# An early gelu of one scratch column, ahead of two copies, in a 24-step transformer kernel

### What does this kernel compute?

```python
def attn_layer(x, Wqkv, qs, ksc, Wo):
    ...                                   # q, k: l2norm, scale, rotary
    sim = jnp.einsum('bhwie,bhwje->bhwij', bq, bk2) * QK_SCALE
    sim = jnp.where(mask, -jnp.finfo(sim.dtype).max, sim)
    attn = jax.nn.softmax(sim, -1)
    out = jnp.einsum('bhwij,bhwje->bhwie', attn, bv2)
    ...
    return out @ Wo

def ffn_layer(x, g, bln, W1, b1, W2, b2):
    xn = (x - mu) / jnp.sqrt(var + 1e-05) * g + bln
    hg = xn @ W1 + b1
    a, gate = jnp.split(hg, 2, -1)
    return a * jax.nn.gelu(gate, approximate=False) @ W2 + b2

for i in range(DEPTH):
    x = attn_layer(shift_tokens(x), ...) + x
    x = ffn_layer(shift_tokens(x), ...) + x
```

### What does the change do?

One more ScalarE instruction in each slot that has a gelu, into a column of its own of a scratch tile, which gets more columns:

```diff
-        warm = sb("warm", [P, STEPS + 3])
+        warm = sb("warm", [P, 2 * STEPS + 3])
...
+            def warm_gelu(n):
+                if not valid(n):
+                    return
+
+                nc.scalar.activation(warm[:, STEPS + 2 + n:STEPS + 3 + n], warm[:, 0:1], ACT.Gelu)
+
...
                 causal_mixed(s - 1)
                 causal_exp(s)
                 next_weights_high(s - 1)
+                warm_gelu(s - 3)
                 probabilities_out(s - 2, 0)
                 probabilities_out(s - 2, 1)
                 gelu(s - 3, 0)
...
-            nc.scalar.activation(warm[:, STEPS + 2:STEPS + 3], warm[:, 0:1], ACT.Silu)
+            nc.scalar.activation(warm[:, 2 * STEPS + 2:2 * STEPS + 3], warm[:, 0:1], ACT.Silu)
```

### What does the profiler show before the change?

The page is one execution under the profiler, slowest core; times in us unless marked ns, Lnnn a source line. Parts: engine busy times, 40 slices in busy tenths (PEclk is TensorE's granted clock), DMA queues, the critical chain, the costliest instruction groups (busy, mean ns, idle before and its releaser), DMA issues.

```text
span 493.9 us, 19888 instructions; the slowest of 8 cores (486.9 to 493.9 us)
## 1 busy us (share of the span) xinstructions
PE 442.1 (90%) x8230; PEld 361.3 (73%) x8230; DVE 411.9 (83%) x859; ACT 338.6 (69%) x607; POOL 321.8 (65%) x204
## 2 busy tenths in 40 slices
PE   5376899989999999999989999999999999999974
PEld 4255677768877777877768777877877788887763
DVE  3677899976999999999996999999999989894424
ACT  2344487765777778787775777687786777867644
POOL 3877596683786696696685596696687669453100
PEclk9997999986999999999997999999999999999996
DMA  6806134233242244124223133234223112211200
GB/s 153 195 2 127 27 89 113 66 75 87 57 110 78 72 104 109 46 79 119 61 73 89 51 93 99 69 85 110 66 57 100 49 48 71 78 36 37 65 1 21
DMA packets 32328, 37.84 MB, mean 77 GB/s; under 512 B 5232, under 2 KB 23024, under 8 KB 32240
## 3 DMA queue, kind: packets, MB, share of 16 engines
q1 hardware_dynamic: 32240, 36.58, 29.2%
HBM read 18.21 MB, written 0.26 MB: 37 GB/s over the span
## 4 chain that ended last, share of the span: by engine, by line
PE 62%; DVE 12%; ACT 11%; issue 10%; POOL 2%; DMA 1%; SPq 1%; ACTq 0%; DVEq 0%; POOLq 0%
PE ring L1082 26%; PE pj L1082 14%; PE sc L1082 9%; PE ring L1115 7%; PE ring L1154 5%; ACT L649 3%; DVE e L873 3%; DVE gate L938 2%; ACT gate L649 2%; ACT pT L580 1%; DMA qsc_sb<-qsc_dram 1%; DVE xs L949 1%; PE ring L1225 1%; ACT kT L580 1%; DVE norm_v L827 1%
## 5 line engine op out<-in xcount | busy, mean ns | idle before, releaser
L505 POOL TENSOR_TENSOR t<-t,norm_r 128x1024 f32<-128x1024 f32 x48 | 90.4, 1904 | 113.7 <-DVE norm_r L798 113.7
L496 POOL TENSOR_TENSOR t<-t 128x1024 f32<-128x1024 f32 x48 | 112.6, 2367 | 3.4 <-DVE t L325 3.4
L815 DVE TENSOR_TENSOR t<-pj,rot 128x512 f32<-128x512 f32 x96 | 66.1, 689 | 20.6 <-ACT sq L575 17.2
L575 ACT ACTIVATE sq<-pj 128x512 f32<-128x512 f32 x96 | 57.4, 597 | 33.3 <-PE pj L1082 32.9
L1082 PEld LDWEIGHTS ring<-pT,v 64*64 64x64 f32 x2304 | 54.1, 138 | 20.2 <-issue 18.1
L1082 PE MATMUL ring<-pT,v 64*64 64x32 f32 x2304 | 62.7, 225 | 5.1 <-issue 4.9
L1082 PE MATMUL pj<-w_hi,xs_hi 128*128 128x512 f32 x96 | 46.6, 485 | 21.3 <-DVE xs_lo L955 17.0
L325 DVE TENSOR_TENSOR t<-pj,rot 128x512 f32<-128x512 f32 x96 | 65.4, 681 | 0.0
L827 DVE TENSOR_REDUCE norm_v<-sq 128x32 f32<-128x2048 f32 x24 | 54.6, 2277 | 0.0
L515 POOL TENSOR_TENSOR pn<-e,den 128x1024 f32<-128x1024 f32 x24 | 45.7, 1904 | 12.1 <-DVE den L891 12.1
L1082 PE MATMUL ring<-pT,v_sb 64*64 64x32 f32 x768 | 53.0, 223 | 0.1
(11 more groups left out here) (119 smaller groups left out, 1010.7 us busy)
## 6 DMA issues: line engine op xcount, KB each, us to landing
v<-v_sb SPq DMA_DIRECT2D x96, 128.0 KB, 2.4
wst<-wqkv_dram SPq DMA_DIRECT2D x66, 128.0 KB, 2.6
v<-v_sb SPq DMA_DIRECT2D x84, 64.0 KB, 2.0
wo_sb<-wo_dram SPq DMA_DIRECT2D x24, 128.0 KB, 2.8
wf_sb<-wf_dram SPq DMA_DIRECT2D x18, 134.5 KB, 2.9
wf_sb<-wf_dram SPq DMA_DIRECT2D x6, 134.0 KB, 3.0
qsc_sb<-qsc_dram SPq DMA_DIRECT2D x6, 128.0 KB, 4.1
v<-wqkv_dram SPq DMA_DIRECT2D x6, 128.0 KB, 4.6
```

Source lines behind the costliest of these rows:

```text
L496: nc.gpsimd.tensor_tensor(v, v, t2[:, g, :], ALU.add).then_inc(joined.sem, 1)
L505: nc.gpsimd.tensor_tensor(v, v, norm_r[:, n % NORMS, g * H:g * H + H].unsqueeze(2).to_broadcast([P, H, D]), ALU.mult).then_inc(normed.sem, 1)
L575: nc.scalar.activation(sq[:, c // 2, h:h + 512], pj[c % 2][:], ACT.Square).then_inc(squared.sem, 1)
L815: nc.vector.tensor_tensor(t1[:, n % 2, g, h:h + 512].rearrange("p (h d) -> p h d", h=heads), bank[:].rearrange("p (h d) -> p h d", h=heads ...
```

### How long did it take before?

| | |
|---|---|
| time, median of 3 runs | 491.35 us (491.33 to 491.85) |
| span of the profiled execution, slowest core | 493.9 us |
| TensorE matmul busy | 442.1 us, 90% |
| VectorE busy | 411.9 us, 83% |
| ScalarE busy | 338.6 us, 69% |
| GpSimd busy | 321.8 us, 65% |
| ScalarE table loads at the gelu, each | 1.283 us, 24 times |
| chain that ended last: PE, issue, DVE, ACT | 62%, 10%, 12%, 11% |

### Faster or slower?

The edit cost 0.54% of the run time.

The change makes the kernel slower: the median is 495.11 us where the kernel before, run beside it, has 492.31 us. The ratio is 1.0054, with a 95% interval of 1.003 to 1.0077, which is 1.5 to 3.8 us. (In some executions the cores of one die get a lower clock and the time is some per cent longer; ratios here are formed without them, so they differ a little from the quotient of the medians.)

A forecast was written before the change was run, and what follows sets the result against it. The prediction took TensorE, busy 90% of the span, to bound the kernel. Its terms summed to a loss of 0.6 + 0.7 + 1.1 - 0.6 = 1.8 us, and it forecast 492.9 us, with a range of 490.6 to 494.4 us.

The forecast's parts named there:

- Some 20 steps are worth 0: Usual steps: the moved load loses nothing, and the product with the gate starts at the same time, so worth 0.
- VectorE is held until w_lo ends: Usual step, VectorE's 128x32 maximum: takes 1.75 us instead of 0.17, held until GpSimd's w_lo ends at 297.26 us.
- The strongest other way: Usual steps: gate product follows the gelu, TensorE gains 0.26 us in some 18 steps; 488.3 us; faster by over 0.2%: 0.10.
- 0.6, 0.7 and 1.1 us in three steps: Last steps with a causal exp: the load pushes pT by 1.48 us, and TensorE waits these times for it.
- 0.56 given back in the last step: Last step, without pT: the load runs in ScalarE's 0.75 us wait, which gives 0.56 us back.
- The sum: Whole kernel: three waits for pT less the time given back, 0.6 + 0.7 + 1.1 - 0.6 = 1.8 us lost.

### Why was the prediction wrong, and what of it was right?

The kernel became slower by 0.54% (interval 0.30 to 0.77%), 495.11 us against 492.31 us. The main cause: in the slots that have a causal exp, the table load for the gelu now stands between that exp and the copies of the transposed probabilities, and TensorE, which used to find pT ready, waits 0.68, 0.79 and 1.46 us for it, 2.9 us in all; 0.64 us come back at the last gelu. With the early gelu kept in the last four steps alone the same three waits are there (to 0.01 us), those steps take 62.1 us instead of 59.3 us, and the ratio is 1.0042 (1.0008 to 1.0076); with it kept in the 20 usual steps alone the waits are gone and the ratio is 0.9965 (0.9923 to 1.0008).

The step of the prediction that failed is the size of its sum: it put the three waits less the time given back at 1.8 us, and the last four steps lost 3.1 us. The third wait was 1.46 us where 1.1 us was forecast, and the base to which the sum was added was 1.0 us too low. The mechanism was right.

- **"Some 20 steps are worth 0."** Right. The usual steps (3, 4, 5) last 17.84, 17.84 and 17.90 us after the change, 17.85, 17.83 and 17.89 us before. The gelu does come about 1.2 us earlier, at no cost, since ScalarE had 1.00 us of idle time ahead of the copies, and TensorE read pT only 1.2 us after the first copy was done.
- **"VectorE is held until w_lo ends"**, w_lo being GpSimd's remainder of the weights. Right, and shown: the 128x32 maximum takes 1.74 us and ends 0.03 us after w_lo, and a tensor_reduce of the same size in its place takes 0.18 us while w_lo runs as before (the kernel before with this replacement has a ratio of 0.9782). The Trainium skill, page "SBUF — State Buffer", section "Who interferes with whom", says that a tensor_scalar can run in a two-port mode, in which it and a GpSimd instruction exclude each other for the whole of the one that issues first, and that a tensor_reduce never contends on this chip. The trace agrees with both, with 1.74 and 0.18 us; that this tensor_scalar ran in such a mode is inferred from its hold.
- **But it was not the last obstacle.** With the hold removed in both kernels, by the same replacement, the early gelu still gave nothing: usual steps are 17.04 us with and without it. VectorE comes to the gate product only when its row maximum is over, 1.1 us after the early gelu is done. The strongest other way (the gate product follows the gelu, 5 us gained) thus had two obstacles, of which the prediction named one.
- **"0.6, 0.7 and 1.1 us in three steps."** Right in the mechanism, mis-sized in the terms. These were the forecast waits of TensorE for pT; they are 0.68, 0.79 and 1.46 us. The third was taken as if TensorE had some 0.4 us of slack in front of pT (1.48 - 1.1); in the kernel before it goes from its product for the hidden layer straight into the product with pT (460.03 + 0.90, then 460.89), 0.25 us after the first copy is done, and after the change it needs 0.23 us from there, so nearly the whole delay of 1.48 us arrives.
- **"0.56 given back in the last step."** The wait for the last gate product fell from 2.18 to 1.54 us, 0.64 us. But the last two steps together lost 1.46 us where 1.1 - 0.56 = 0.54 us was forecast. Part of that isn't this mechanism. TensorE has a stop of 0.49, 0.76 or 1.04 us amid the last products with pT, with no releaser in the profile, on 4 of 8 cores before and on 6 of 8 after the change. Between cores whose stop is the same, the two steps take 25.17, 25.44 and 25.71 us before and 26.03, 26.31 and 26.58 us after: 0.87 us more, close to the third wait less what the last gelu gives back (1.46 - 0.64 = 0.82 us). With the early gelu in the last four steps alone they take 26.04 and 26.31 us for the first two lengths of the stop, with it in the usual steps alone 25.17 and 25.45 us. The other 0.6 us of the 1.46 lies in which cores stop and for how long, and in the clock. Before, the four cores without the stop waited 0.5 us for ScalarE's copy of the mixed values instead and took 25.08 us; after, on the two others the granted clock fell to 0.5 to 0.8 in these steps, and they took 28.6 and 28.3 us. What causes the stops and the fall of the clock, and whether the change makes either more frequent, isn't shown.
- **The sum.** A loss of 1.8 us was forecast, and the last four steps measure 0.74 + 0.86 + 1.46 = 3.1 us; 2.8 us is the difference of the medians. The prediction started from 491.35 us, the median of three runs, and the kernel before has 492.31 us over 20 runs. Its own sum also gives 491.35 + 1.8 = 493.15 us and not the 492.9 us that it states. Of the 2.2 us between 492.9 and 495.11 us, 1.0 is thus the base, 1.0 the loss and 0.25 that slip. Together they put the time 0.7 us above the range (494.4 us), whose upper side left too little for a base that rests on three runs.

The clock isn't needed to explain the three waits: on core 2, from 422 us to the end of the last step, the granted clock is 1.00 (2.4 GHz) in every stretch of both traces.

The Trainium skill, page "ScalarE: Activation LUTs", section "What ACT_TABLE_LOAD costs", gives 1283 ns for a load and some 1380 ns more for a drain, 2.66 us a switch. The load agrees, at 1.283 us in all 24 cases of a core. The drain isn't seen here: after the change the copy of the weights ends at 289.17 us, the load begins at 289.18 and the next function at 290.48, so the switch costs 1.3 us. The measurement decides, and the waits above are those of 1.3 us and the 0.2 us instruction.

### What carries over to other kernels?

Hoisting a table load is free only where the engine's idle time in front of the work that it now precedes, and the time that the reader of that work leaves, cover it (here 1.48 us against 1.00 us of idle time and a reader that came 1.2 us later). A pipeline's last steps can have another instruction there, and no idle time, so read each kind of step by itself, not the usual one alone. Ask also who reads the thing that comes earlier, and what that reader does in the meantime: here the reader was busy or held on its own engine, and 20 earlier gelus bought nothing. Where the slot without the obstacle and the slot with it can be told apart in the code, put the early load only in the first.

### What did the runs show of the hardware?

- A 128x32 tensor_scalar on VectorE, 0.17 us of work, lasts about 1.75 us when a GpSimd tensor_tensor on SBUF of 1.8 us has just begun, and ends 0.03 to 0.04 us after it; where it comes later in that instruction it lasts less (0.45 and 0.68 us) and ends with it all the same. A tensor_reduce of the same data isn't held. The exchange of this one instruction made the kernel 2.2% faster (ratio 0.9782, interval 0.9728 to 0.9836), which is four times the loss that was studied. In the chain of waits of the kernel before, what was left of the hold after the gelu, 1.28 us, stood as "issue" between the gelu and the gate product, which looks as if the gelu had been late.
- A wait of 0.26 us that a page shows in front of one product understated the delay behind it: with the cause removed the step shrank by 0.79 us, because a second wait, of 0.41 us before the projection, hung on the same engine's row of work.
